# Attention and a routed expert layer in one kernel: VectorE's dependent chains are taken apart around the weight-splitting units, a norm's means are taken after the slot's tile work, and some links between its instructions are dropped

## What was changed

VectorE's round is written out slot by slot, in place of a loop over the slots that calls one function per stage. The 48 low units and the tile thirds keep their slots, but a low unit now often stands between an instruction and the one that needs its result. `chain` gives a `mark`, which raises the semaphore at once and returns the wait, to be placed later. The sum of means that nothing read (`ln_sum`) is gone. A norm's `bn_aggr` moves behind the tile third of its slot. The softmax maximum is one reduction over all 1024 elements instead of two folds and a reduction over 256. The reciprocal of a norm has no link of its own. The instructions of the send and of the routing change their order, and the bias and relu of the values move from slot 11 into the routing chain of slot 10. The second half of the tile selection (`selected`) moves from before the tile third of slot 5 to behind it. No other engine's program changes.

```diff
--- before.py
+++ after.py
...
-        ln_sum = sb("ln_sum", [P, 3, ROW_TILES], fp32)
...
-        sm_fold = sb("sm_fold", [P, 4, P], bf16)
...
             n = [0]
-            def link(ins):
+            def mark(ins):
                 n[0] += 1
                 ins.then_inc(semaphore, 1)
-                eng.wait_ge(semaphore, start + n[0])
-            return link, n
+                value = start + n[0]
+                return lambda: eng.wait_ge(semaphore, value)
+            def link(ins):
+                mark(ins)()
+            return mark, link, n
         def rounds(eng, round_):
...
-            def norm_stats(link, which, src):
+            def norm_stats(mark, which, src):
                 for t in range(ROW_TILES):
                     ins = dve.bn_stats(ln_stats[:, which, t, :], src[:, t, :])
-                link(ins)
-                dve.tensor_tensor(ln_sum[:, which, :], ln_stats[:, which, :, 1], ln_stats[:, which, :, 4], ALU.add)
+                return mark(ins)
+            def norm_mean(which):
                 for t in range(ROW_TILES):
                     ins = dve.bn_aggr(ln_mv[:, which, t, :], ln_stats[:, which, t, :])
                 ins.then_inc(s_var[which], 1)
-            def norm_rows(link, which, b, src, dsts, centred):
+            def centre(mark, which, b, src, centred):
                 dve.wait_ge(s_root[which], b + 1)
-                link(dve.reciprocal(ln_inv[:, which, :], ln_std[:, which, :]))
+                dve.reciprocal(ln_inv[:, which, :], ln_std[:, which, :])
                 for t in range(ROW_TILES):
                     ins = dve.tensor_scalar(centred[:, t, :], src[:, t, :], ln_mv[:, which, t, 0:1],
                                             None, ALU.subtract)
-                link(ins)
-                for d in dsts:
-                    for t in range(ROW_TILES):
-                        ins = dve.tensor_scalar(d(t), centred[:, t, :], ln_inv[:, which, t:t + 1], None, ALU.mult)
+                return mark(ins)
+            def scale(which, centred, dst):
+                for t in range(ROW_TILES):
+                    ins = dve.tensor_scalar(dst(t), centred[:, t, :], ln_inv[:, which, t:t + 1], None, ALU.mult)
                 return ins
-
...
             def projection(i, par, n):
...
                     d = dst[:, par, h * SEQ:(h + 1) * SEQ]
                     ins = dve.tensor_scalar(d, d, qk_biasf[:, n, h:h + 1], 0.0, ALU.add, ALU.max)
                 ins.then_inc(done, 1)
-
...
             def select(link, tiles, up):
...
                 dve.tensor_tensor(hidden[:, k, 0:w], gated[:, k, 0:w], ps_gu[k][:, w:2 * w], ALU.mult
                                   ).then_inc(s_h, 1)
+            def low_part(i, p):
+                unit = split_unit(i, p, 2)
+                if unit is not None:
+                    u, c, k, at, w = unit
+                    dve.wait_ge(s_remainder, min(u + 2, 3 * c + 3))
+                    dve.wait_ge(s_mid, u + 1)
+                    dve.tensor_tensor(gu_w[:, c * PARTS + 2, at:at + w], ps_split[u % SPLIT_BANKS][:, 0:w],
+                                      gu_w[:, c * PARTS + 1, at:at + w], ALU.subtract).then_inc(s_lo, 1)
             def round_(i, par, m, pair):
                 other = 1 - par
                 x3, xn3 = rows(x_in[:, par, :]), rows(xn[:, :])
-                link0, _ = chain(dve, c_ln1, i * LN_LINKS + 1)
-                link1, _ = chain(dve, c_ln1, (i + 1) * LN_LINKS)
-                link2, n2 = chain(dve, c_out, (i - 2) * OUT_LINKS)
-                link3, n3 = chain(dve, c_rt, (i - 2) * RT_LINKS)
-                link4, n4 = chain(dve, c_send, (i - 3) * SEND_LINKS)
-                link5, n5 = chain(dve, c_sm, (i - 1) * SM_LINKS)
+                o, z = rows(oo[:, :]), rows(x1[:, par, :])
+                p4 = probs[:, :].rearrange("p (u n) -> p u n", u=4)
+                pay_out = payload[:, other * 4:other * 4 + 4, :].rearrange("p (t k) n -> p t k n", k=TOP_K)
+                prob = pay_out[:, :, :, DIM // 2 + 1].bitcast(fp32)
+                pairs = [P, ROW_TILES, EXPERTS, EXPERTS]
+                each = [P, ROW_TILES, TOP_K, EXPERTS]
+                mine = logits[:, :, :].unsqueeze(3).to_broadcast(pairs)
+                theirs = logits[:, :, :].unsqueeze(2).to_broadcast(pairs)
+                mark0, _, _ = chain(dve, c_ln1, i * LN_LINKS + 1)
+                mark1, _, _ = chain(dve, c_ln1, (i + 1) * LN_LINKS)
+                mark2, _, n2 = chain(dve, c_out, (i - 2) * OUT_LINKS)
+                mark3, _, n3 = chain(dve, c_rt, (i - 2) * RT_LINKS)
+                mark4, _, n4 = chain(dve, c_send, (i - 3) * SEND_LINKS)
+                mark5, _, n5 = chain(dve, c_sm, (i - 1) * SM_LINKS)
                 selects = from_group(m, -1)
                 picks = 1 if isinstance(m, int) and m == -1 else GROUP
-                for p in range(12):
...
+                attends, leaves, sends = has(i, 1), has(i, 2), has(i, 3)
+                def tile_part(p):
                     tile = tile_at(i, m, p)
                     if tile is not None:
                         multiply(*tile, p % 3)
-            def batch_in(b, par, loads, link):
-
-                dve.wait_ge(s_x[par], 16 * loads)
-                norm_stats(link, 0, rows(x_in[:, par, :]))
-
-            batch_in(0, 0, 1, chain(dve, c_ln1, 0)[0])
+                if has(i, 0):
+                    wait(dve, s_xT_ps, i)
+                    centred = centre(mark0, 0, i, x3, xn3)
+                low_part(i, 0)
+                if has(i, 0):
+                    centred()
+                    scale(0, xn3, lambda t: xn3[:, t, :]).then_inc(s_xn, 1)
+                if sends:
+                    dve.wait_ge(s_place_ps, i - 2)
+                    dve.tensor_copy(total[:, :], ps_total)
+                    mark4(dve.tensor_tensor(
+                        place[:, :, :], ps_place.rearrange("p (t e) -> p t e", t=ROW_TILES),
+                        region_start[:, :].unsqueeze(1).to_broadcast([P, ROW_TILES, EXPERTS]), ALU.add))()
+                    dve.tensor_tensor(picked2[:, :, :, :], chosen[:, :, :, :],
+                                      place[:, :, :].unsqueeze(2).to_broadcast(each), ALU.mult).then_inc(s_placed, 1)
+                tile_part(0)
+                if sends:
+                    dve.wait_ge(s_gexp, i - 2)
+                    more = mark4(dve.tensor_scalar(denom[:, :], gap_exp[:, :], 1.0, None, ALU.add))
+                    dve.wait_ge(s_placed, i - 2)
+                    summed = mark4(dve.tensor_reduce(slotf[:, :, :], picked2[:, :, :, :], AX.X, ALU.add))
+                    more()
+                    first = mark4(dve.reciprocal(prob[:, :, 0], denom[:, :]))
+                    told = mark4(dve.tensor_copy(pay_out[:, :, :, DIM // 2], dest[:, :, :]))
+                    summed()
+                    dve.tensor_copy(slot[:, other, :], slotf[:, :, :].rearrange("p t k -> p (t k)"))
+                    first()
+                    dve.tensor_tensor(prob[:, :, 1], prob[:, :, 0], gap_exp[:, :], ALU.mult)
+                    told()
+                    dve.tensor_scalar(dest[:, :, :], dest[:, :, :], SEQ, None, ALU.add).then_inc(s_slot, 1)
+                    assert n4[0] == SEND_LINKS, n4
+                if leaves:
+                    dve.wait_ge(s_o, i - 1)
+                    biased = mark2(dve.tensor_tensor(
+                        o, o, row_bias[:, 1:2, :].to_broadcast([P, ROW_TILES, DIM]), ALU.add))
+                low_part(i, 1)
+                if leaves:
+                    biased()
+                    mark2(dve.tensor_scalar(o, o, 0.0, None, ALU.max))()
+                    known = norm_stats(mark2, 1, o)
+                    known()
+                tile_part(1)
+                if leaves:
+                    norm_mean(1)
+                if attends:
+                    dve.wait_ge(s_s, 2 * i)
+                    scaled = mark5(dve.tensor_scalar(probs[:, :], probs[:, :], SCALE_BF16, None, ALU.mult))
+                low_part(i, 2)
+                if attends:
+                    scaled()
+                    highest = mark5(dve.tensor_reduce(sm_max[:, :], p4, AX.X, ALU.max))
+                tile_part(2)
+                if attends:
+                    highest()
+                    for u in range(4):
+                        ins = dve.tensor_scalar(p4[:, u, :], p4[:, u, :], sm_max[:, u:u + 1], None, ALU.subtract)
+                    ins.then_inc(s_sub, 1)
+                low_part(i, 3)
+                if selects:
+                    _, link6, n6 = chain(dve, c_sel, (m + 1) * SEL_LINKS)
+                    select(link6, picks, False)
+                tile_part(3)
+                if leaves:
+                    centred = centre(mark2, 1, i - 2, o, o)
+                low_part(i, 4)
+                if leaves:
+                    centred()
+                    mark2(scale(1, o, lambda t: o[:, t, :]))()
+                    dve.wait_ge(s_xa[par], 16 * pair)
```

(135 more changed lines are left out.)

60 lines of the change are left out of this document (removed).

## The computation

```python
def _layernorm(x, axis=-1, eps=1e-05):
    m = jnp.mean(x, axis=axis, keepdims=True)
    v = jnp.var(x, axis=axis, keepdims=True)
    return (x - m) / jnp.sqrt(v + eps)
...
    q = relu(base @ Wq.T + bq)
    k = relu(base @ Wk.T + bk)
    v = relu(base @ Wv.T + bv)
    ...
    scores = jnp.einsum('bhqd,bhkd->bhqk', q, k) * jnp.asarray(scale, q.dtype)
    attn = jax.nn.softmax(scores, axis=-1)
    y = jnp.einsum('bhqk,bhkd->bhqd', attn, v)
    ...
    y = relu(y @ Wo.T + bo)
...
    logits = xf @ router_w.T
    top_v, top_i = jax.lax.top_k(logits, K)
    probs = jax.nn.softmax(top_v.astype(jnp.float32), axis=-1).astype(logits.dtype)
    combine = jnp.sum(jax.nn.one_hot(top_i, E, dtype=x.dtype) * probs[..., None], axis=1)
    g = jnp.einsum('th,efh->etf', xf, gate_w)
    u = jnp.einsum('th,efh->etf', xf, up_w)
    y = jnp.einsum('etf,ehf->eth', jax.nn.silu(g) * u, down_w)
    out = jnp.einsum('te,eth->th', combine, y)
...
    x = x + _layernorm(_L0_attn_ref(_layernorm(x, axis=-1), ...), axis=-1)
    x = x + _layernorm(_L0_ffn_ref(_layernorm(x, axis=-1), ...), axis=-1)
```

## The kernel as it stood

| | |
|---|---|
| median of 3 executions | 723.28 us |
| the profiled execution, its own time | 725.61 us |
| its span in the trace | 723.8 us |
| TensorE matmul busy | 647.9 us (90%) |
| VectorE busy | 456.6 us (63%) |
| ScalarE busy | 354.4 us (49%) |
| GpSimd busy | 261.0 us (36%) |

### One profiled run, no edit

The page is one execution under the profiler, slowest core; times in us unless marked ns, Lnnn a source line. Parts: engine busy times, 40 slices in busy tenths (PEclk is TensorE's granted clock), DMA queues, the critical chain, the costliest instruction groups (busy, mean ns, idle before and its releaser), DMA issues.

```text
span 723.8 us, 16182 instructions
## 1 busy us (share of the span) xinstructions
PE 647.9 (90%) x3708; PEld 424.0 (59%) x3709; DVE 456.6 (63%) x1865; ACT 354.4 (49%) x1004; POOL 261.0 (36%) x459
## 2 busy tenths in 40 slices
PE   2975866999999999999999999999999999999392
PEld 1542433667676666767676766766666566666241
DVE  4788899786877788687777878585551111111066
ACT  3755455464646546464646556453333333333134
POOL 6215223243453434343443434244355111111145
PEclk9889898999999999999999999999999999999797
DMA  7999020354454544454454545344565644344583
GB/s 217 314 271 271 8 74 19 87 167 136 126 152 142 161 134 135 139 157 137 122 160 142 150 126 166 104 158 144 169 181 174 209 147 148 117 146 149 191 346 160
DMA packets 73761, 113.11 MB, mean 156 GB/s; under 512 B 39117, under 2 KB 52943, under 8 KB 73696
## 3 DMA queue, kind: packets, MB, share of 16 engines
q1 hardware_dynamic: 63600, 82.23, 37.3%
q0 software_dynamic: 10096, 30.17, 13.0%
HBM read 93.80 MB, written 20.46 MB: 158 GB/s over the span
## 4 chain that ended last, share of the span: by engine, by line
PE 61%; DVE 18%; issue 7%; ACT 5%; DMA 3%; POOL 2%; SPq 2%; DVEq 0%; ACTq 0%; POOLq 0%
PE bank L816 24%; PE bank L839 19%; PE bank L826 5%; PE bank L1037 4%; PE bank L870 2%; DVE gu_w L1318 2%; DVE ln_stats L1065 1%; PE bank L951 1%; ACT L688 1%; DMA expert_out<-y_buf,meta 1%; POOL dispatched L572 1%; DVE work L1076 1%; DVE gated_hidden L1243 1%; ACT work L735 1%; DVE sm_total L1102 1%
## 5 line engine op out<-in xcount | busy, mean ns | idle before, releaser
L816 PE MATMUL bank<-gu_w,xT_buf 128*128 x1278 | 282.4, 356 | 1.0 <-issue 0.9
L839 PE MATMUL bank<-down_w,hT 128*128 128x256 f32 (+2 forms) x852 | 224.5, 386 | 3.0 <-ACT y_buf L702 1.0
L688 ACT ACTIVATE gated_hidden<-bank 128x230 f32<-128x230 f32 (+1 forms) x213 | 77.4, 363 | 252.1 <-PE bank L816 249.8
L816 PEld LDWEIGHTS bank<-gu_w,xT_buf 128*128 128x128 bf16 x1278 | 123.6, 97 | 115.3 <-issue 2.6
L1243 DVE TENSOR_TENSOR gated_hidden<-gated_hidden,bank 128x230 f32<-128x230 f32 (+1 forms) x213 | 83.2, 390 | 164.1 <-ACT gated_hidden L688 157.8
L839 PEld LDWEIGHTS bank<-down_w,hT 128*128 128x128 f32 (+2 forms) x852 | 145.6, 191 | 17.9 <-issue 3.1
L562 POOL TENSOR_TENSOR pace<-half 128x1 bf16<-128x1 bf16 x103 | 20.7, 201 | 277.1 <-ACT y_buf L702 191.9
L826 PE MATMUL bank<-identf,gated_hidden 128*128 128x128 f32 (+2 forms) x426 | 81.6, 273 | 4.4 <-DVE gated_hidden L1243 3.3
L826 PEld LDWEIGHTS bank<-identf,gated_hidden 128*128 128x128 f32 (+2 forms) x426 | 56.5, 135 | 38.9 <-DVE gated_hidden L1243 6.8
L593 POOL DMA_INDIRECT expert_out<-y_buf,meta x71 | 72.5, 1022 | 15.0 <-issue 9.4
L572 POOL DMA_INDIRECT dispatched<-payload,slot x64 | 64.3, 1005 | 22.3 <-issue 22.3
(11 more groups left out here) (167 smaller groups left out, 803.9 us busy)
## 6 DMA issues: line engine op xcount, KB each, us to landing
down_w<-in_down_dram SPq DMA_DIRECT2D x71, 768.0 KB
gu_w<-in_gate_up_dram POOLq DMA_DIRECT2D x8, 1376.0 KB, 14.3
gu_w<-expert_out SPq DMA_DIRECT2D x14, 512.0 KB, 9.2
gu_w<-in_gate_up_dram POOLq DMA_DIRECT2D x8, 688.0 KB, 17.3
work<-in_base_dram SPq DMA_DIRECT2D x32, 128.0 KB, 4.6
out_dram<-gu_w SPq DMA_DIRECT2D x7, 512.0 KB, 2.6
xT_buf<-dispatched SPq DMA_TRANSPOSE x142
residual<-work SPq DMA_DIRECT2D x16, 128.0 KB, 4.5
```

The lines of the kernel that those rows point to most:

```text
L688: act.activation(gated[:, k, 0:w], ps_gu[k][:, 0:w], ACT.Silu).then_inc(s_gated, 1)
L816: last = pe.matmul(ps_gu[k][:, 0:w], xT_buf[:, n, q // PARTS, :], gu_w[:, bass.ds(first + q, 1), THIRD_AT[k]:THIRD_AT[k] + w] .rearrange(" ...
L839: last = pe.matmul(ps_out, hT[0:size, k, q, :], down_w[0:size, n % 2, at:at + DIM], start=(k == 0 and q == 0), stop=(k == 2 and q == 1))
```

## On the chip

Slower: a run takes 1.0% more time than it did.

The changed kernel took 731.15 us, the median of 4 executions (728.93 to 733.36), beside 723.16 us for the kernel before, the median of 4: a ratio of 1.0102, 95% interval 1.0076 to 1.0127. It is slower by about 8 us. The profiled execution took 732.31 us (before: 725.61), and its span is 729.4 us (before: 723.8). The traces so differ by 5.6 us where the medians differ by 8.0, as the profiled execution of the kernel before was 2.5 us longer than its median and that of the changed kernel 1.2 us.

What follows compares the result with a forecast made beforehand. VectorE was taken to bound the kernel up to about 123 us, TensorE in the tile rounds. Gains of 4.5 and 0.5 us made 5.0 us off 723.3, so 718.3 us, 8 times in 10 between 714.5 and 722.3.

Steps and rivals of the forecast that it cites:

- two regimes: Whole kernel: TensorE waits for VectorE up to about 123 us; then tiles run with TensorE busy 39.63 of 40 us.
- a term of 0.5 us gained for all the tile rounds: Tile rounds, where TensorE is full: VectorE's savings have almost nothing to shorten, so only 0.5 us was added.
- The rival way: Tile rounds: late values and selection delay TensorE 0.6 us in some 13 rounds, 7.8 us, giving 726.6; slower had chance 0.07.
- a hidden link: VectorE's small instructions: dependent ones start after 0.20 us, others after 0.08; hiding a link is worth about 0.1 us.
- The send: VectorE's send instructions in each round: forecast to save about 0.4 us.
- The split of the weights: VectorE's path from about 31 to 123 us: 1.4 us saved a round over 3.2 rounds, 4.5 us.
- The maximum: VectorE's softmax maximum: brings nothing, as folds and reduction took 1.24 us and a 1024-element reduction takes 1.20.

## Afterwards

### Why the prediction was wrong

**What bounds.** The prediction saw two regimes: until 123 us, while the weights are split, TensorE waits for VectorE; in the tile rounds TensorE is busy 39.63 us of 40. Both readings hold, but for the end of the split: its last unit ended at 128.0 us, not at 122.8. What was made of the second, a term of 0.5 us gained for all the tile rounds, failed. A full TensorE says that there is little to gain. It doesn't say how near VectorE's results come to the moment at which they are needed. That had been in the trace of before: in 3 of 11 tile rounds TensorE waited 0.48 to 0.69 us for the softmax quotients, and in the other 8 they had an estimated 0.9 us to spare (their sum started 0.7 us after ScalarE's activation for the tile third of slot 5, and TensorE's waits are what is over 1.6 us). A delay of 1.4 us doesn't fit into that.

**The main cause.** The change moved the second half of the tile selection, ten small instructions of 1.4 us, from ahead of the projection and the tile third of slot 5 to behind them. These two wait for ScalarE, which just there loads a table, takes the exponential, and loads a table back. Before, the selection filled this time. Now VectorE idles 1.42 and 1.19 us in it, as the trace of one round shows, runs the selection afterwards, and its softmax quotients come later: 2.3 us after ScalarE's activation for the tile third, where it was 0.7 us in 8 of 11 rounds. TensorE waited for them 8.4 us in the 11 rounds where it had waited 1.7 us, and the 11 rounds took 361.4 us in place of 352.3. That is the outcome: 9.1 us lost, against 3.1 us gained earlier and 0.5 later, 5.6 us between the two traces (8.0 between the medians). With the selection alone put back the changed kernel took 721.09 us, 0.9954 of the kernel before; with the selection alone moved in the kernel before that took 733.58 us, 1.0125 of its time.

**By which of its consumers.** The tile numbers also start the loads of the tiles' rows. With the selection early and spare work that delays the quotients by 1.3 us, the rounds took 8.9 us more than without the spare work, at 732.39 us in all, with no wait for rows. So the quotients carry most of it. The wait for rows in the 11 rounds grew from nothing to 1.0 us in the changed kernel, and to 2.6 us with the selection alone moved in the kernel before. With the selection moved behind the quotients it was 26.8 us, and the kernel took 760.94 us: the late numbers have a price of their own, of which the changed kernel paid little. Of its 9.1 us, 6.7 are the transposes' longer wait and 1.0 the rows'. The other 1.4 us no wait accounts for, but they go with the waits: a round in which the transposes wait is 0.15 to 0.20 us longer than its wait explains, in the kernel before (32.98 us with a wait of 0.69, 32.72 with 0.48, 32.83 with 0.58, against 32.09 without one) as in the changed kernel (32.95 with 0.70). Why is open.

**The rival way.** The prediction named this very delay as its strongest way to end slower, together with the values' bias and relu in slot 10, at 726.6 us and a chance of 0.07. The values don't matter: with these alone put back in slot 11 the kernel took 734.64 us, and the rounds stayed at 361.6 us. The price of this way was near: 7.8 us (0.6 us in each of 13 rounds) for 9.1 us in 11 rounds. The one step that failed is that it was left out of the sum. The term for the tile rounds stood at 0.5 us gained where it was 9.1 us lost, because the 1.4 us of the selection were not set against the waits for ScalarE that they had been covering, and the small chance came by the same step.

**The links.** An instruction that needs the one before it started 0.20 us after it, and one that doesn't 0.08 us, so a hidden link was taken to be worth about 0.1 us. The send, which writes the places and weights of a batch's rows for the experts, was put at 0.4 us and shrank by 0.6, from 1.17 to 0.57 us. The Trainium skill, on its page "VectorE: DVE Perf Modes", section "The DRAIN you can't avoid", says that between chained copies a semaphore costs nothing extra, and that a next operation that isn't held starts earlier. The trace decides for small instructions in this kernel: a link costs, and the reordered send is shorter by half with the same seven instructions.

**The split of the weights.** The term was 4.5 us, 1.4 us a round up to 123 us; up to the split's real end it would have been an estimated 4.7. In the traces the last unit that splits the weights ended 4.7 us earlier (123.3 for 128.0 us). That this came by the hidden links isn't shown to the microsecond. With nothing but the selection moved in the kernel before, the last unit ended at 124.0 us: in rounds 4 and 5 the late selection lets a unit go ahead that had stood behind its 1.4 us, and that execution was 1.4 us ahead at the first transposes already (22.99 for 24.43 us). Executions scatter by some 2 us here: in four kernels with the same code up to there the third group of transposes starts at 69.19 to 71.33 us. The fairest pair is the changed kernel with the selection put back, where the last unit ended at 122.0 us, 6.0 us earlier. So a gain of the size of the term is there; how near 4.5 us came is in part luck.

At the first transposes of the tile rounds 3.1 of the 4.7 us were left. TensorE runs 24 matmuls ahead of the first tile to warm its clock. They took 5.30 us before and 2.79 us after. Then TensorE stood idle, 0.86 us before and 3.18 us after, until 1.0 us after the last unit's end in both. Before:

```profile
122.90:128.20 5.30, 5.29 (x24) 3.43 (x24) 4.96 (x23) 3.02 (x5) 0.89 (x2) 0.50 0.00 0
129.00:131.80 2.80, 2.75 (x16) 1.65 (x17) 2.34 (x11) 0.96 (x2) 0.00 (x0) 1.00 0.14 24
```

After:

```profile
118.40:121.20 2.80, 2.76 (x24) 2.22 (x24) 2.52 (x14) 2.76 (x6) 1.04 (x3) 1.00 0.07 24
124.30:126.80 2.50, 2.46 (x7) 1.10 (x8) 2.33 (x10) 0.00 (x0) 0.20 (x1) 0.50 0.02 0
```

Each line is a window with the busy times of TensorE, its weight loads, VectorE, ScalarE and GpSimd, and then TensorE's granted clock. Before, TensorE came to the warming after 3.48 us of idle time, the warming ran at 0.50 (1.2 GHz), and the first tile at full clock. After, it came to it after 1.81 us of idle time, the warming ran at full clock and was over early, and behind the 3.18 us of idle time the first tile's matmuls ran at 0.50: the first six took 2.48 us for 1.34. The Trainium skill, on "TensorE: Matmul & The Clock Gate", section "Part 1: The HAM clock gate (the "warmup" mystery)", says that activity releases the throttle and an idle engine goes back to it; both windows agree.

**The maximum.** One reduction over 1024 elements in place of two folds and a shorter reduction was expected to bring nothing. Up to the start of the next instruction it takes 1.24 us, as the three instructions did. That holds.

**The size without the fault.** With the selection put back, the rest of the change gave 3.1 us by the medians (724.14 to 721.09), where 5.0 were forecast, and 5.2 us between the profiled spans (723.8 to 718.6). Its 11 tile rounds took 349.97 us for 352.28: 2.3 us gained where 0.5 had been added, as the three waits for the quotients, 1.7 us, are gone as well.

### What to carry to other kernels

An instruction that waits for another engine is a place where work is free: before moving a block behind such a wait, look in the trace of before at what the engine would do in its place, because a wait that is covered shows no idle time. Where the bounding engine is full, ask of each result how close it comes to its need; three small waits in eleven rounds were the sign that the slack was small, under the 1.4 us that the move added. A change that is made of many moves deserves a sum for each consumer behind each move, not only for each link that is saved.

### What the runs showed of the hardware

- A same-engine link between small instructions of VectorE is not free: seven instructions of the send with their links took 1.17 us in the old order and 0.57 us in the new one.
- Fixed warming work doesn't give a fixed clock. 24 matmuls at full clock took 2.79 us and were followed by 3.18 us of idle time, after which the granted clock was 0.50; at half clock they took 5.30 us, ended 0.86 us before the tiles, and the clock was 1.00.
- ScalarE's switch to the exponential and back: each table load took 1.28 us. The load started 0.02 us after the instruction before it, and the exponential 0.01 us after the load's end:

```profile
250.71 0.28 ACT L699 ACTIVATE hT<-bank 100x128 f32<-100x128 f32 x1
251.01 1.28 ACT L738 ACT_TABLE_LOAD   x1
252.30 1.06 ACT L738 ACTIVATE work<-work 128x1024 bf16<-128x1024 bf16 x1
253.26 0.58 ACT L710 ACTIVATE work<-bank 128x512 bf16<-128x512 f32 x1
253.86 1.28 ACT L691 ACT_TABLE_LOAD   x1
255.15 0.36 ACT L691 ACTIVATE gated_hidden<-bank 128x228 f32<-128x228 f32 x1
```

  These 4.5 us of ScalarE are what the two waits of VectorE in slot 5 stand on: the projection's begins once L710 is done, the tile third's once L691 is.
